# Halved matmuls for the last two key tiles, an early accumulator sum, ScalarE roots in two norms, and alternating integers and signs

### Which function is being tuned?

```python
x = x + cosine_similarity(layernorm(x) @ Wv.T + bv, ctx @ Wt.T + bt)
x = x + quantised_gated_mlp(layernorm(x))      # 384 hidden, one maximum over ALL tokens per quantisation
x = x + cross_attention(layernorm(x), ctx)     # 8 heads of 128
x = x + mixture_of_experts(layernorm(x))       # 8 experts, top 2, 512 hidden, exact gelu
...
# cross_attention
qh, kh, vh = heads(x @ Wq), heads(ctx @ Wk), heads(ctx @ Wv)
sim = qh @ kh.T * 128 ** -0.5
sim = (sim - sim.mean(-1)) * 1.5 + sim.mean(-1)
out = concat(softmax(sim) @ vh) @ Wout + bout
```

### Which lines change?

- The last two key tiles of the second half of heads are multiplied in two column halves: columns 0 to 255 of both tiles go to the old accumulator, then columns 256 to 511 of both tiles go to a new one, in the bank of the first half of heads. ScalarE copies the new one to O_last, and the last two heads are projected by two matmuls each, from O and from O_last.
- xs and x_odd are summed ahead of the last pair of heads; that pair is then added to xs head after head.
- The two norms of the own tokens take a square root on ScalarE and a reciprocal on VectorE, in place of GpSimd's power. ScalarE loads the tables of Sqrt, Exp, Sqrt and Gelu where it loaded Exp and Gelu.
- The transposed tokens of the last norm are copied by VectorE, not by ScalarE.
- The integers of the own down projection and their signs alternate by chunk on VectorE.
- Fillers: 8 for 9 at the attention norm, 10 for 14 at the expert norm.

```diff
@@ -109,7 +109,7 @@
             watt = early("watt", [P, NH, 2 * D + 2 * C])
         qT = sb("qT", [C, NH * P])
         qT_hi, qT_lo = sb("qT_hi", [CW, NH * P], fp32r), sb("qT_lo", [C, NH * P], fp32r)
-        O = sb("O", [CW, 2, HALF])
+        O, O_last = sb("O", [CW, 2, HALF]), sb("O_last", [CW, HALF // 2])
         E = sb("E", [P, NB, HALF])
         P_lo = sb("P_lo", [P, NB, HALF], fp32r)
         P_hi = sb("P_hi", [P, NB, HALF], fp32r)
@@ -159,7 +159,8 @@
         max_ps, max_ready, mrow_ps, mrow_ready = sem("max_ps"), sem("max_ready"), sem("mrow_ps"), sem("mrow_ready")
         st_ps, exp_ready, hi_dve, lo_dve, pv_ps = (sem("st_ps"), sem("exp_ready"), sem("hi_dve"), sem("lo_dve"),
                                                             sem("pv_ps"))
-        out_ready, y_ps = sem("out_ready"), sem("y_ps")
+        out_ready, y_ps, last_pair = sem("out_ready"), sem("y_ps"), sem("last_pair")
+        root_ready = sem("root_ready")
         x4T_ps, x4T_ready, logit_ps, dtop_ready, etop_ready, gates_ready = (
             sem("x4T_ps"), sem("x4T_ready"), sem("logit_ps"), sem("dtop_ready"), sem("etop_ready"), sem("gates_ready"))
         hid_ps, hid_ready, ey_ps, ey_added = sem("hid_ps"), sem("hid_ready"), sem("ey_ps"), sem("ey_added")
@@ -183,8 +184,8 @@
         WARM = {"first loads": 18, "second layer norm": (4, 4), "token integers": 7, "up scale": 6,
-                "quantisation": {2: 24, 3: 22, 4: 6}, "attention layer norm": 9,
-                "row of maxima": 1, "expert layer norm": 14}
+                "quantisation": {2: 24, 3: 22, 4: 6}, "attention layer norm": 8,
+                "row of maxima": 1, "expert layer norm": 10}
         def hi_by_vector(u, t):
@@ -245,8 +246,8 @@
             def rstd_pow(k):
-                b = slice(k * HB, (k + 1) * HB) if k < 2 else slice(0, 1)
-                pool.wait_ge(var_ready, k + 1 if k < 2 else k + 3)
+                b = slice(k * HB, (k + 1) * HB)
+                pool.wait_ge(var_ready, k + 1)
                 g.tensor_tensor(out=rstd[:, b], in0=mv[:, b, 1], in1=minus_half[:, b], op=ALU.pow).then_inc(rstd_ready, 1)
             g.memset(base_e[:, :], E1)
@@ -288,7 +289,6 @@
                 g.tensor_scalar(gq_wide[:, c - 1, :], g_raw[:, c, :], qs[:, 1, 1:2], MAGIC, ALU.mult, ALU.add
                                 ).then_inc(gq_pool, 1)
-            rstd_pow(2)
             pool.wait_ge(ld["small1"], 16)
             pool.wait_ge(xn_ready, NB + 1)
             g.tensor_tensor(out=xs[:, 0, :], in0=xs[:, 0, :], in1=s1("bout", P), op=ALU.add).then_inc(bout_added, 1)
@@ -298,7 +298,6 @@
                 pool.wait_ge(q_raw_ready, 2 + u)
                 g.tensor_tensor(out=qT_lo[:, cols(u)], in0=qT[:, cols(u)], in1=qT_hi[0:C, cols(u)].bitcast(fp32),
                                 op=ALU.subtract).then_inc(q_lo_ready, 1)
-            rstd_pow(3)
             pool.wait_ge(dtop_ready, 1)
             g.tensor_tensor(out=etop[:, :], in0=base_e[:, :], in1=dtop[:, :], op=ALU.pow).then_inc(etop_ready, 1)
@@ -530,6 +529,17 @@
                 mm(o, ctx_lo[:, t, :], P_hi[:, t, :], start=False, stop=False)
                 mm(o, ctx_hi[:, t, :], P_lo[:, t, :], start=False, stop=(t == NB - 1)).then_inc(pv_ps, 1)
+            def last_outputs(k):
+
+                c = slice(k * HALF // 2, (k + 1) * HALF // 2)
+                o = ps[0:CW, OUT_BANKS[1 - k], c]
+                for t in range(NB - 2, NB):
+                    pe.wait_ge(lo_dve, NB + t + 1)
+                    mm(o, ctx_hi[:, t, :], P_hi[:, t, c], start=(k == 1 and t == NB - 2), stop=False)
+                    mm(o, ctx_lo[:, t, :], P_hi[:, t, c], start=False, stop=False)
+                    i = mm(o, ctx_hi[:, t, :], P_lo[:, t, c], start=False, stop=(t == NB - 1))
+                i.then_inc(last_pair, 1)
+
             def y_place(u, j):
                 return ps[:, 4 + 2 * u + j // 2, j % 2 * BW:(j % 2 + 1) * BW]
@@ -539,6 +549,17 @@
                     if j % 2 == 0:
                         pe.wait_ge(out_ready, 2 * u + j // 2 + 1)
                     i = mm(y_place(u, j), O[:, u, j * P:(j + 1) * P], Bh[:, u * HH + j, :], start=True, stop=True)
+                    if j % 2 == 1:
+                        i.then_inc(y_ps, 1)
+
+            def project_last():
+
+                for j in range(HH):
+                    pe.wait_ge(out_ready, 3 if j < 2 else 4)
+                    i = mm(y_place(1, j), O[:, 1, j * P:(j + 1) * P], Bh[:, HH + j, :], start=True, stop=(j < 2))
+                    if j >= 2:
+                        pe.wait_ge(out_ready, 5)
+                        i = mm(y_place(1, j), O_last[:, (j - 2) * P:(j - 1) * P], Bh[:, HH + j, :], start=False, stop=True)
                     if j % 2 == 1:
                         i.then_inc(y_ps, 1)
@@ -571,9 +592,10 @@
                     output_tile(1, t - LAG)
                 if t == 5:
                     project_out(0)
-            for t in range(NB - LAG, NB):
-                output_tile(1, t)
-            project_out(1)
+            output_tile(1, NB - LAG)
+            last_outputs(0)
+            last_outputs(1)
+            project_last()
             keep_clock_up(2, WARM["expert layer norm"])
@@ -747,7 +769,12 @@
                 af(pq[:, c, :], act3[:, c, :], ACT.Copy, scale=qs[:, 3, 1:2]).then_inc(pq_act, 1)
             af(sgn[:, :, :], g_raw[:, :, 0:P], ACT.Sign).then_inc(sgn_g_ready, 1)
             af(sgn_u[:, :, :], ps[:, 0:3, 0:P], ACT.Sign).then_inc(u_own_ready, 1)
-            nc.scalar.preload_act_table(ACT.Exp)
+            nc.scalar.preload_act_table(ACT.Sqrt)
+
+            def own_deviation(k):
+                act.wait_ge(var_ready, 5 + k)
+                af(std[:, 0:1], mv[:, 0, 1:2], ACT.Sqrt).then_inc(root_ready, 1)
+            own_deviation(0)
             act.wait_ge(x3T_ps, 1)
             af(x3T[:, :], ps[:, 7, 0:P], ACT.Copy).then_inc(x3T_ready, 1)
@@ -764,13 +791,17 @@
             act.wait_ge(q_ps, 3)
             take_queries(2, qT_hi, q_hi_ready)
             take_queries(2, qT, q_raw_ready)
+            nc.scalar.preload_act_table(ACT.Exp)
             def max_row(f):
                 act.wait_ge(mrow_ps, f + 1)
                 af(qT_hi[C:CW, cols(f)], ps[C:CW, ROW_BANKS[f], :], ACT.Copy).then_inc(mrow_ready, 1)
             def take_output(u):
-                act.wait_ge(pv_ps, NB * (u + 1))
+                if u == 0:
+                    act.wait_ge(pv_ps, NB)
+                else:
+                    act.wait_ge(last_pair, 1)
                 for k in range(2):
                     c = slice(k * HALF // 2, (k + 1) * HALF // 2)
                     af(O[:, u, c], ps[0:CW, OUT_BANKS[u], c], ACT.Copy).then_inc(out_ready, 1)
@@ -790,11 +821,13 @@
                     i.then_inc(exp_ready, 1)
                     if u == 0 and t == NB - 2:
                         max_row(1)
+            nc.scalar.preload_act_table(ACT.Sqrt)
+            take_output(1)
+            act.wait_ge(last_pair, 2)
+            af(O_last[:, :], ps[0:CW, OUT_BANKS[0], HALF // 2:HALF], ACT.Copy).then_inc(out_ready, 1)
+            own_deviation(1)
             nc.scalar.preload_act_table(ACT.Gelu)
-            take_output(1)
-
-            act.wait_ge(x4T_ps, 1)
-            af(x4T[:, :], ps[:, 0, 0:P], ACT.Copy).then_inc(x4T_ready, 1)
+
             for e in range(NE):
                 for c in range(FC1):
                     act.wait_ge(hid_ps, FC1 * e + c + 1)
@@ -1049,13 +1082,20 @@
             link(global_max(4))
             so = qs[:, 4, 2:3]
-            for c in range(FC0):
+            def own_integers(c):
                 to_integers(o_own[:, c, :], act3[:, c, 0:P], 4, MAGIC).then_inc(own_ready, 1)
-            dve.wait_ge(sgn_ready, 1)
-            for c in range(FC0):
+
+            def with_sign(c):
                 dve.wait_ge(own_ready, c + 1)
                 v.scalar_tensor_tensor(out=o_own[:, c, :], in0=o_own[:, c, :], scalar=MAGIC, in1=sgn[:, c, :],
                                        op0=ALU.subtract, op1=ALU.mult).then_inc(o_ready, 1)
+            own_integers(0)
+            own_integers(1)
+            dve.wait_ge(sgn_ready, 1)
+            with_sign(0)
+            own_integers(2)
+            with_sign(1)
+            with_sign(2)
             link(v.tensor_scalar(so, qs[:, 4, 0:1], qs[:, 4, 4:5], None, ALU.mult))
             dve.wait_ge(down_ps, 1)
             link(v.scalar_tensor_tensor(out=xs[:, 0, :], in0=ps[:, 0, 0:D], scalar=so, in1=xs[:, 0, :], op0=ALU.mult,
@@ -1064,7 +1104,8 @@
             link(token_stats(0))
             norm_stats(0, 1)
-            dve.wait_ge(rstd_ready, 3)
+            dve.wait_ge(root_ready, 1)
+            link(v.reciprocal(rstd[:, 0:1], std[:, 0:1]))
             normalise(0).then_inc(xn_ready, 1)
             def head_max(hd):
@@ -1083,8 +1124,8 @@
             added = [0, 0]
-            def add_heads(u):
-                for k in range(2):
+            def add_heads(u, pairs):
+                for k in pairs:
```

(15 more changed lines are left out.)

### Where does the old version spend its time?

How to read it: one execution, slowest core, us unless ns; L and a number is a source line. 1 busy time by engine, 2 the same in 40 slices (tenths; PEclk the granted TensorE clock), 3 DMA queues, 4 the chain that set the end, 5 groups by cost and what they waited for, 6 DMA issues and landing times.

```text
span 112.2 us, 1875 instructions; the slowest of 8 cores (110.9 to 112.2 us)
## 1 busy us (share of the span) xinstructions
PE 102.1 (91%) x678; PEld 87.1 (78%) x678; DVE 81.6 (73%) x230; ACT 65.6 (58%) x134; POOL 21.2 (19%) x36
## 2 busy tenths in 40 slices
PE   5986999979899999897979999999999998999991
PEld 5973769878688898895957667777777497999990
DVE  5886687898999999899509939957766763383432
ACT  5003789485986999990054079694462810865740
POOL 7070008900398300000115400000000002100000
PEclk9999999999999999999999999999999999999999
DMA  3999999999600000000000000000000000000000
GB/s 93 177 292 331 294 328 339 327 330 307 251 9 6 3 0 0 0 0 6 0 0 3 0 0 0 0 0 6 0 0 0 0 0 0 0 0 0 6 0 23
DMA packets 1704, 8.78 MB, mean 78 GB/s; under 512 B 192, under 2 KB 576, under 8 KB 1312
## 3 DMA queue, kind: packets, MB, share of 16 engines
q1 hardware_dynamic: 1552, 8.61, 24.8%
q10 hardware_dynamic: 144, 0.07, 0.2%
HBM read 8.61 MB, written 0.07 MB: 77 GB/s over the span
## 4 chain that ended last, share of the span: by engine, by line
PE 54%; DVE 23%; DMA 6%; issue 5%; ACT 5%; POOL 4%; SPq 1%; DVEq 0%; ACTq 0%
PE ps L590 7%; DMA ctxT<-ctxT_dram 6%; PE ps L598 6%; DVE max_cols L1072 4%; PE ps L312 4%; PE ps L529 3%; PE ps L530 3%; PE ps L531 3%; DVE act L1003 3%; PE ps L520 3%; PE ps L521 3%; PE ps L522 3%; DVE amax L981 3%; POOL xs L269 3%; PE ps L443 2%
## 5 line engine op out<-in xcount | busy, mean ns | idle before, releaser
L312 PE MATMUL ps<-ones 128*128 128x128 f32 x230 | 29.9, 290 | 1.3 <-POOL minus_half L241 1.3
L312 PEld LDWEIGHTS ps<-ones 128*128 128x128 f32 x230 | 29.1, 206 | 1.4 <-POOL minus_half L241 1.3
L787 ACT ACTIVATE E<-ps 128x512 f32<-128x512 f32 x16 | 9.7, 604 | 7.3 <-PE ps L522 6.6
L1081 DVE TENSOR_TENSOR P_lo<-E,P_hi 128x512 fp32r<-128x512 f32 x16 | 10.9, 689 | 4.1 <-ACT P_hi L789 3.9
L250 POOL TENSOR_TENSOR rstd<-mv,minus_half 128x4 f32<-128x4 f32 (+1 forms) x4 | 3.2, 798 | 51.7 <-DVE mv L824 51.7
L801 ACT ACTIVATE hid<-ps,small 128x128 f32<-128x128 f32 x32 | 9.1, 369 | 4.4 <-PE ps L590 4.4
L1072 DVE TENSOR_REDUCE max_cols<-ps 128x1 fp32r<-128x1024 f32 x8 | 9.4, 1216 | 2.8 <-PE ps L486 2.8
L590 PE MATMUL ps<-x4T,w 128*128 128x128 f32 x64 | 8.6, 278 | 0.4 <-ACT x4T L797 0.4
L598 PE MATMUL ps<-w,hid 128*128 128x128 f32 x64 | 8.3, 275 | 0.0
L590 PEld LDWEIGHTS ps<-x4T,w 128*128 128x128 f32 x64 | 7.8, 192 | 0.6 <-ACT x4T L797 0.6
L981 DVE TENSOR_REDUCE amax<-ps 128x1 f32<-128x512 f32 x12 | 7.9, 686 | 0.0
(11 more groups left out here) (193 smaller groups left out, 205.9 us busy)
## 6 DMA issues: line engine op xcount, KB each, us to landing
w<-w_dram SPq DMA_DIRECT2D x2, 2048.0 KB, 22.6
watt<-watt_dram SPq DMA_DIRECT2D x1, 1792.0 KB, 13.6
wf<-wf_dram SPq DMA_DIRECT2D x1, 576.0 KB, 8.2
xs<-x_dram SPq DMA_DIRECT2D x2, 256.0 KB, 3.9
b<-b_dram SPq DMA_DIRECT2D x1, 512.0 KB, 26.0
ctxT<-ctxT_dram SPq DMA_DIRECT2D x1, 384.0 KB, 7.2
ctx<-ctx_dram SPq DMA_DIRECT2D x1, 384.0 KB, 14.2
small<-small_dram SPq DMA_DIRECT2D x1, 88.0 KB, 14.0
```

The lines of the kernel that those rows point to most:

```text
L312: mm(ps[:, bank, 0:P], ones[:, :], ones[:, :], start=True, stop=True)
L787: i = af(E[:, t, :], o, ACT.Exp, scale=SM_SCALE)
L1081: v.tensor_tensor(P_lo[:, t, :], E[:, t, :], P_hi[:, t, :].bitcast(fp32), ALU.subtract).then_inc(lo_dve, 1)
```

### How long did it take before?

| | us |
|---|---|
| time, median of 3 runs | 113.88 (113.51 to 114.1) |
| time of the profiled execution | 113.99 |
| its span on the slowest core, 6 | 112.2 |
| spans of the 8 cores | 110.9 to 112.2 |
| TensorE busy | 102.1 (91%) |
| VectorE busy | 81.6 (73%) |
| ScalarE busy | 65.6 (58%) |
| GpSimd busy | 21.2 (19%) |
| granted TensorE clock, mean by core | 0.998 to 1.000 |

### What was predicted before the run?

Where the change acts, dependent chains of waits were taken as the bound, not an engine's limit. Norms 0.26 us plus last tiles net 0.04 us gave 0.30 us off 113.88, about 113.55 us; range 112.95 to 114.15.

### What happened to the run time?

About level: a run takes 0.49% less time than it did.

The changed kernel takes 113.38 us (median of 20 runs) against 114.07 us of the kernel before (20 runs): ratio 0.9951, 95% interval 0.9937 to 0.9965, or about 0.56 us less (0.40 to 0.72). A few runs of the kernel before lie well above its median and are left out of the ratio. The profiled execution's slowest core, 3, has a span of 111.6 us, and the granted TensorE clock is 0.999 to 1.000 on all cores.

The account below looks back on a forecast made before the run.

Parts of the forecast that it names:

- The norms: Norms before attention and before the experts: the wait before normalising becomes 0.54 us, 0.13 us saved, twice.
- three hand-overs: In each norm's path through root and reciprocal: estimated at about 0.17 us of the 0.54 us wait.
- The table loads: ScalarE's table loads around the norms: claimed to fall where ScalarE waits anyway.
- The last tiles' projection: End of attention: copy runs under the second half's matmuls, projection starts at 89.75 instead of 90.03, 0.28 us earlier.
- The tail's loss: VectorE's additions after attention: last pair chained into one accumulator, behind the sum and a waiting reciprocal, 0.24 us more.
- The own down projection's integers and signs in turn: Down integers on VectorE: same six operations, last sign ends when it did, nothing saved.
- The copy of the transposed tokens on VectorE: Last norm's transposed tokens: the copy, moved to VectorE, costs what it did.
- Fewer filler matmuls: Before the transposition: TensorE idles some 0.6 us, its clock falls, about 115.6 us; slower by over 0.5% given 0.13.

### Why was the prediction right, and its gain too small?

The main cause of the measured 0.56 us (0.40 to 0.72) is the replacement of GpSimd's power by a ScalarE root and a VectorE reciprocal in the two norms of the core's own tokens: 0.21 us in each. In the traces the gain is 0.51 us, taken from the first integer of the core's own down projection to the end of the store's issue. With the norms' part put alone into the kernel before (roots and reciprocals, the transposed tokens' copy on VectorE, fewer filler matmuls), this stretch fell from 58.26 to 57.86 us; with GpSimd's powers put back into the changed kernel, it rose from 57.75 to 58.17 us.

The forecast was 113.55 us, 0.3 us off, within 112.95 to 114.15; the measured 113.38 us lies in the range, and the gain of 0.49% sits at the bound of 0.5% between "within" and "faster". The gain itself was forecast at little more than half its size. That the two times are only 0.17 us apart is in part luck: the forecast started from 113.88 us, and the kernel before came out at 114.07 us beside the changed one. Two sums of the forecast are also rounded unevenly: 0.68 less 0.54 is 0.14 us and not 0.13, and 0.30 us off 113.88 is 113.58.

- **The norms, forecast 0.26 us, measured 0.42 us: the term that was mis-sized.** The wait between a norm's statistics and its normalisation was to fall from 0.68 to 0.54 us. The prediction took the root and the reciprocal from rows, at 0.21 us (a root of four columns) and 0.16 us (its row has 0.17), which the trace bore out (0.20 and 0.16 to 0.17 us). It then added an estimated 0.17 us, with no row behind it, for three hand-overs. They took 0.10 us together, so the wait fell to 0.47 us and not to 0.54. GpSimd's path had 0.56 us of its own for one column and 0.08 us ahead of it. The Trainium skill (GPSIMD Engine Reference, 2.1 Instruction dispatch) tells of a software dispatcher on that engine and of a completion that waits for all eight of its cores. The trace shows the price, 0.56 us against ScalarE's 0.20 us for one column, and not what it is made of.
- **The table loads, said to fall where ScalarE waits: right.** In the changed kernel the load of Gelu's table starts 0.02 us after the root ends and takes 1.28 us. The first Gelu, 0.58 us after the load, is released by TensorE and starts 0.53 us after the first expert matmul, as in the kernel before. The Trainium skill (ScalarE: Activation LUTs, What ACT_TABLE_LOAD costs) puts a drain of about 1,380 ns beside the load's 1,283 ns, 2.66 us per switch; by that, as an estimate, the first Gelu would have come about 0.8 us later. The load agrees with the trace, the drain doesn't appear in it.
- **The last tiles' projection, forecast 0.28 us earlier: right, 0.27 us.** ScalarE's copy of the first half runs under the second half's matmuls, and TensorE enters the projection without its idle 0.47 us. The first row sums come another 0.07 us sooner after it, which was not foreseen.
- **The tail's loss, forecast 0.24 us, measured 0.26 us: right in size, the mechanism only in part.** The prediction blamed the chain of the last pair's additions into one accumulator, behind the sum and a waiting reciprocal. With the last pair added to two accumulators again, only 0.05 us returned (57.70 us): VectorE then waits 0.20 us for the last pair of heads, which the halved tiles deliver later, since each of the two heads needs a second matmul behind a third ScalarE copy. So the halving itself spends 0.20 us of the 0.34 us that it wins, and the early sum with the chain behind it, which fills that wait, costs 0.05 us more than it saves. Net, the tail gives 0.08 us (forecast 0.04); that the size of the loss came out is in part luck.
- **The own down projection's integers and signs in turn, forecast nothing: 0.02 us.** The first sign is ready earlier, but the last one ends when it did.
- **The copy of the transposed tokens on VectorE, forecast at no cost: nearly right,** 0.02 us more.
- **Fewer filler matmuls (on ones, queued in TensorE's waits), seen only as a risk for the clock: a step that was missed.** The risk did not come: the clock stayed at 0.999 to 1.000, that is at 2.4 GHz, with 0.43 us of idle ahead of the transposition, and at 1.000 with 0.65 us in the kernel that had the norms' part alone. But the cut is a condition of half the gain: with the 9 and 14 fillers of the kernel before, the changed kernel needs 58.00 us instead of 57.75, because the last fillers stand ahead of the expert norm's transposition in TensorE's queue until 0.36 us after the tokens are ready. The attention norm's ninth filler held nothing.

One thing stays open: the halved tiles were not run alone in the kernel before, so their 0.08 us, the early sum included, is read from the traces and bounded by the 0.09 us that all other parts gave with the powers put back.

### What carries over to other kernels?

Price the engines by what a step of one column takes on each, and not by its share of a wider one: ScalarE's root took 0.20 us for one column and 0.21 for four, a VectorE reciprocal 0.16 us for one and 0.15 to 0.17 for four, GpSimd's power 0.56 us for one and 1.03 for four. Take the hand-overs from the trace too: here two engines in turn (0.47 us) beat one slower engine (0.68 us). When a wait is shortened, shorten the filler work that was fitted to it, or the engine that carries the fillers will keep the old wait. Before splitting a transfer to start a consumer earlier, follow the last piece as well as the first: the first pair of heads came 0.34 us sooner, the end of the additions only 0.08 us.

### What did the runs show of the hardware?

A semaphore hand-over between ScalarE and VectorE on single-column operands showed as 0.03 to 0.04 us in every run with the root; from VectorE to GpSimd it showed as 0.08 us. Matmuls of 256 columns followed each other 0.12 us apart, half of the 0.23 us of 512 columns, so that twelve halves cost about what six whole ones did. And eight cores that start this part up to 1.3 us apart ran the 58 us behind it within 0.03 us of each other in both kernels.
